# An early-fusion model of two layers on one core: stacked logits in layer two, split-fp16 projections in layer one

## What was changed

In layer two the high and low parts of the keys and of the queries are written to DRAM, and read back by three copies each so that one head has its 16 rows three times below each other, 48 rows: keys as (high, high, low), queries as (high, low, high). One product over 48 rows per head, 164 columns wide, then gives what three products over 128 rows gave for up to three heads. This holds for all eight sequences; the block matrix, its zeros and its mask are gone. The projections of the next sequence move one to three units earlier in the step. In layer one GpSimd splits the weights once and the normalized tokens in every step in fp16 parts, and each projection becomes three fp16 products.

```diff
-        kb = [ednf[:, i * KC * HH * T:(i + 1) * KC * HH * T].bitcast(f16).rearrange("p (k c h t) -> p k c h t", k=2, c=KC, h=HH) for i in range(2)]
...
+        ROWS = 3 * HD
+        KST, QST = range(2)
+        stack = [[ednf[0:ROWS, (2 * i + x) * KC * HH * T // 2:(2 * i + x + 1) * KC * HH * T // 2].bitcast(f16).rearrange("p (h c t) -> p h c t", h=HH, c=KC)
+                  for x in range(2)] for i in range(2)]
...
+        x0p = spare[1][:, X0:X0 + KC * T].bitcast(f16).rearrange("p (k c t) -> p k c t", k=2, c=KC)
...
+        kq_dram = nc.dram_tensor("keys_queries", (2, HH, HD, 2, KC * T), f16, kind="Internal").ap()
...
-            def key_blocks(b):
-                sp.wait_ge(s_k1p, b + 1)
-                since(sp, s_sps, NU1 * (b - 1))
-                for n in range(HH):
-                    rows = slice(n * HD, (n + 1) * HD)
-                    sp.dma_start(kblocks[b % 2][rows, :, n, :], ksb1[rows, :, :]).then_inc(s_kbd, 16)
...
+            KPARTS, QPARTS = (0, 0, 1), (0, 1, 0)
+
+            def stacked(b):
+
+                since(sp, s_sps, NU1 * (b - 1))
+                sp.wait_ge(s_k1p, b + 1)
+                since(sp, s_kst, 48 * b)
+                sp.dma_start(kq_dram[KST].rearrange("h d k n -> (h d) (k n)"), ksb1[:, :, :].rearrange("p x t -> p (x t)")).then_inc(s_stkout, 16)
+                sp.wait_ge(s_stkout, 32 * b + 16)
+                for i, k in enumerate(KPARTS):
+                    sp.dma_start(stack[b % 2][KST][i * HD:(i + 1) * HD, :, :, :].rearrange("p h c t -> p h (c t)"),
+                                 kq_dram[KST, :, :, k, :].rearrange("h d n -> d h n")).then_inc(s_kst, 16)
+                sp.wait_ge(s_q1p, b + 1)
+                since(sp, s_qst, 48 * b)
+                sp.dma_start(kq_dram[QST].rearrange("h d k n -> (h d) (k n)"), q1[b % 2][:, :, :, :].rearrange("p k c t -> p (k c t)")).then_inc(s_stkout, 16)
+                sp.wait_ge(s_stkout, 32 * b + 32)
+                for i, k in enumerate(QPARTS):
+                    sp.dma_start(stack[b % 2][QST][i * HD:(i + 1) * HD, :, :, :].rearrange("p h c t -> p h (c t)"),
+                                 kq_dram[QST, :, :, k, :].rearrange("h d n -> d h n")).then_inc(s_qst, 16)
...
             def keys(b):
                 since(pe, s_vsb, b)
+                pe.wait_ge(s_xTp1, b + 1)
                 for o in range(KC):
                     for c in range(KC):
-                        last = mm(bank[2][:, o * T:(o + 1) * T], wk[:, c, o * P:(o + 1) * P], xnT[:, c, :],
-                                  start=(c == 0), stop=(c == KC - 1))
+                        for i, (kw, kx) in enumerate(PRODUCTS):
+                            last = mm(bank[2][:, o * T:(o + 1) * T], wkp[:, c, o * P:(o + 1) * P, kw], x0p[:, kx, c, :],
+                                      start=(c == 0 and i == 0), stop=(c == KC - 1 and i == 2))
...
-            def logits1(b, p, u, first):
+            def logits1(b, p, u):
                 half, t, n, w = UNITS1[u]
                 if u == 0:
-                    pe.wait_ge(s_q1p, b + 1)
-                if first and u % (NU1 // 2) == 0:
-                    pe.wait_ge(s_kb, 2 * half + 2)
-                elif u == 0:
-                    pe.wait_ge(s_kbd, 16 * HH * b)
+                    pe.wait_ge(s_kst, 48 * (b + 1))
+                    pe.wait_ge(s_qst, 48 * (b + 1))
                 since(pe, s_min, NU1 * b + u - 1)
-                for i, (kw, kx) in enumerate(PRODUCTS):
-                    last = mm(bank[4 + u % 2][0:TT, 0:w * T], q1[p][:, kw, half, t * TT:(t + 1) * TT], kb[p][:, kx, half, n:n + w, :],
-                              start=(i == 0), stop=(i == 2))
+                for i in range(w):
+                    last = mm(bank[4 + u % 2][0:TT, i * T:(i + 1) * T], stack[p][QST][:, n + i, half, t * TT:(t + 1) * TT],
+                              stack[p][KST][:, n + i, half, :], start=True, stop=True)
                 last.then_inc(s_sps, 1)
...
                     if not final:
-                        if u == 4:
+                        if u == 3:
                             turn1(b + 1)
+                        elif u == 5:
+                            keys1(b + 1)
                         elif u == 6:
-                            keys1(b + 1)
-                        elif u == 9:
                             queries1(b + 1)
...
+            def token_parts(b, c):
+                pool.wait_ge(s_xT, b + 1)
+                since(pool, s_v, b)
+                c(g.tensor_copy(x0p[:, 0, :, :], xnT[:, :, :]))
+                g.tensor_tensor(x0p[:, 1, :, :], xnT[:, :, :], x0p[:, 0, :, :], ALU.subtract).then_inc(s_xTp1, 1)
...
                 pool.wait_ge(s_qe, b + 1)
                 g.tensor_tensor(qb[p][:, 1, :, :], qe[:, 1:2, :].to_broadcast([P, GH, T]),
                                 gmask[:, :].unsqueeze(2).to_broadcast([P, GH, T]), ALU.mult).then_inc(s_qb1, 1)
+                if b + 1 < B:
+                    token_parts(b + 1, Chain(pool, gch, 18 + 7 * b + 6))
```

More of the change, by code:

```diff
@@ L78, in early_fusion_kernel @@
         ident = sb("ident", [P, P])
-        hmask = sb("hmask", [P, HH])
         gmask = sb("gmask", [P, GH])
@@ L244, in early_fusion_kernel @@
         ednf = edn[:, :, :].rearrange("p j n -> p (j n)")
-        kb = [ednf[:, i * KC * HH * T:(i + 1) * KC * HH * T].bitcast(f16).rearrange("p (k c h t) -> p k c h t", k=2, c=KC, h=HH) for i in range(2)]
-        kblocks = [ednf[:, i * KC * HH * T:(i + 1) * KC * HH * T].bitcast(f16).rearrange("p (x h t) -> p x h t", x=2 * KC, h=HH) for i in range(2)]
+        ROWS = 3 * HD
+        KST, QST = range(2)
+        stack = [[ednf[0:ROWS, (2 * i + x) * KC * HH * T // 2:(2 * i + x + 1) * KC * HH * T // 2].bitcast(f16).rearrange("p (h c t) -> p h c t", h=HH, c=KC)
+                  for x in range(2)] for i in range(2)]
         hid.append(ednf[:, 0:FFC * GN].rearrange("p (j n) -> p j n", j=FFC))
@@ L264, in early_fusion_kernel @@
         xnTp = xnT[:, :, :].rearrange("p c t -> p (c t)").bitcast(f16).rearrange("p (k c t) -> p k c t", k=2, c=KC)
+        X0 = KC * GH * T
+        x0p = spare[1][:, X0:X0 + KC * T].bitcast(f16).rearrange("p (k c t) -> p k c t", k=2, c=KC)
         b2c = sb("b2c", [P, KC])
-        heads = sb("heads", [P, HH, T], f16)
         xpart = [tiles[:, (2 + i) * KC * GN:(3 + i) * KC * GN].bitcast(f16).rearrange("p (k c n) -> p k c n", k=2, c=KC) for i in range(2)]
@@ L280, in early_fusion_kernel @@
         s_xTp1 = sem("xT1_parts")
-        s_q1ps, s_k1ps, s_v1ps, s_q1, s_k1, s_v1, s_kb, s_q1p, s_k1p, s_kbd, s_kz, s_hb = [sem(n) for n in ("q1_ps", "k1_ps", "v1_ps", "q1_sb", "k1_sb", "v1_sb", "k1_masked", "q1_parts", "k1_parts", "k1_blocks_in", "k1_buffers", "h_biased")]
+        s_q1ps, s_k1ps, s_v1ps, s_q1, s_k1, s_v1, s_stkout, s_q1p, s_k1p, s_kst, s_qst, s_hb = [sem(n) for n in ("q1_ps", "k1_ps", "v1_ps", "q1_sb", "k1_sb", "v1_sb", "rows1_out", "q1_parts", "k1_parts", "k1_stacked", "q1_stacked", "h_biased")]
         s_sps, s_min, s_p, s_ptps, s_pv1 = [sem(n) for n in ("logits1_ps", "logits1_sb", "probs", "probsT_ps", "pv1_ps")]
@@ L414, in _ @@
                 store(2 * i + 1, 1)
-            def key_blocks(b):
+            KPARTS, QPARTS = (0, 0, 1), (0, 1, 0)
+            def stacked(b):
+                since(sp, s_sps, NU1 * (b - 1))
                 sp.wait_ge(s_k1p, b + 1)
-                since(sp, s_sps, NU1 * (b - 1))
-                for n in range(HH):
-                    rows = slice(n * HD, (n + 1) * HD)
-                    sp.dma_start(kblocks[b % 2][rows, :, n, :], ksb1[rows, :, :]).then_inc(s_kbd, 16)
-            sp.wait_ge(s_kz, 2)
-            key_blocks(1)
-            key_blocks(2)
+                since(sp, s_kst, 48 * b)
[11 more added lines that the diff above has]
+                                 kq_dram[QST, :, :, k, :].rearrange("h d n -> d h n")).then_inc(s_qst, 16)
+            stacked(0)
+            stacked(1)
+            stacked(2)
             for b in range(B):
@@ L428, in _ @@
                 if b + 3 < B:
-                    key_blocks(b + 3)
+                    stacked(b + 3)
             for b in range(B):
@@ L484, in queries @@
                     for c in range(KC):
-                        last = mm(bank[0][:, o * T:(o + 1) * T], wq[:, c, o * P:(o + 1) * P], xnT[:, c, :],
-                                  start=(c == 0), stop=(c == KC - 1))
+                        for i, (kw, kx) in enumerate(PRODUCTS):
+                            last = mm(bank[0][:, o * T:(o + 1) * T], wqp[:, c, o * P:(o + 1) * P, kw], x0p[:, kx, c, :],
+                                      start=(c == 0 and i == 0), stop=(c == KC - 1 and i == 2))
                 last.then_inc(s_q, 1)
@@ L492, in values @@
                     for c in range(KC):
-                        last = mm(bank[2][0:TT, t * D:(t + 1) * D], xnT[:, c, t * TT:(t + 1) * TT], wv[:, c, :],
-                                  start=(c == 0), stop=(c == KC - 1))
+                        for i, (kw, kx) in enumerate(PRODUCTS):
```

(71 more changed lines are left out.)

## What the kernel has to compute

```python
def _L0_attn_ref(x, q_w, k_w, v_w, o_w, ...):
    q = (x @ q_w.T).reshape(Bx, Tx, H, E)      # H = 16 heads, E = 16
    k = (x @ k_w.T).reshape(Bx, Tx, H, E)
    v = (x @ v_w.T).reshape(Bx, Tx, H, E)
    ...
def _L1_attn_ref(x, qkv_w, qkv_b, out_w, out_b, decay_alpha):
    qkv = x @ qkv_w.T + qkv_b
    ...
    logits = jnp.einsum('bhqd,bhkd->bhqk', q, k) / SCALE
    logits = logits - alpha[:, None, None] * dist[None]
    attn = jax.nn.softmax(logits, axis=-1)
    out = jnp.einsum('bhqk,bhkd->bhqd', attn, v)
    ...
h = h + _L0_attn_ref(_layernorm(h, axis=-1), ...)
h = h + _L0_ffn_ref(_layernorm(h, axis=-1), ...)
h = h + _L1_attn_ref(_layernorm(h, axis=-1), ...)
h = h + _L1_ffn_ref(_layernorm(h, axis=-1), ...)
```

## The kernel as it stood

| what | value |
|---|---|
| median of three runs | 582.48 us (581.35 to 582.78) |
| the profiled execution | 582.05 us, span 580.2 us |
| busy | TensorE 526.4 us (91%), VectorE 377.4 (65%), ScalarE 336.2 (58%), GpSimd 240.4 (41%) |
| layer one's attention, keys product to keys product | 65.49 to 81.47 us |
| layer two's attention, about | 320 to 504 us |
| all logits products of layer two, line 803 | 288, 69.4 us |
| masking of the first keys on VectorE, line 1876 | 2.02 and 1.59 us |
| a copy of key blocks, 20.5 KB, x56 | 1.9 us from issue to landing |
| GpSimd's longest wait at the start, before line 1967 | 18.8 us |
| granted TensorE clock, mean | 0.975 |

### Its profile

The page is one execution under the profiler, slowest core; times in us unless marked ns, Lnnn a source line. Parts: engine busy times, 40 slices in busy tenths (PEclk is TensorE's granted clock), DMA queues, the critical chain, the costliest instruction groups (busy, mean ns, idle before and its releaser), DMA issues.

```text
span 580.2 us, 14052 instructions
## 1 busy us (share of the span) xinstructions
PE 526.4 (91%) x4608; PEld 390.3 (67%) x4609; DVE 377.4 (65%) x1247; ACT 336.2 (58%) x1019; POOL 240.4 (41%) x252
## 2 busy tenths in 40 slices
PE   6679999999898999999989788999999999889996
PEld 4567777777565676667766565777777777656774
DVE  0456677765366894445534777888888887648753
ACT  2466787865250653333322397888888888747330
POOL 4164566645002464697518874463552030012000
PEclk9789999999798999999999999999999999898999
DMA  7346100000391125122111110111110000000002
GB/s 227 101 129 228 50 25 24 23 24 24 108 407 57 46 85 206 64 72 73 45 44 48 29 38 18 34 42 29 29 46 17 12 16 21 2 25 1 7 28 60
DMA packets 25346, 37.20 MB, mean 64 GB/s; under 512 B 8654, under 2 KB 19638, under 8 KB 24446
## 3 DMA queue, kind: packets, MB, share of 16 engines
q1 hardware_dynamic: 19580, 21.36, 12.0%
q0 software_dynamic: 2880, 6.82, 4.2%
q10 hardware_dynamic: 2836, 8.37, 4.0%
HBM read 26.19 MB, written 6.36 MB: 56 GB/s over the span
## 4 chain that ended last, share of the span: by engine, by line
PE 58%; DVE 13%; ACT 8%; issue 7%; DMA 7%; SPq 4%; DVEq 0%; ACTq 0%
PE pair L803 6%; PE pair L966 5%; PE pair L686 5%; PE bank L813 4%; PE bank L703 4%; ACT eup L1287 3%; DMA tiles<-in_edn 3%; PE bank L633 3%; DMA h<-in_txt 3%; PE bank L539 2%; DVE eup L1736 2%; PE pair L865 2%; PE pair L843 2%; PE pair L514 2%; PE bank L933 2%
## 5 line engine op out<-in xcount | busy, mean ns | idle before, releaser
L1287 ACT ACTIVATE eup<-eup,mn 82x164 f32<-82x164 f32 x256 | 107.8, 423 | 32.4 <-DVE mn L1736 32.1
L1736 DVE CUSTOM_DVE_ANT_0 eup<-pair,qb 82x164 f32<-82x164 f32 x256 | 69.9, 319 | 18.6 <-PE pair L803 18.0
L803 PE MATMUL pair<-edn,eup 128*82 128x492 f16 (+1 forms) x288 | 69.4, 350 | 4.4 <-DVE h L1548 3.2
L813 PEld LDWEIGHTS bank<-ident,eup 82*82 82x82 f32 x512 | 44.2, 121 | 29.0 <-ACT eup L1287 14.2
L813 PE MATMUL bank<-ident,eup 82*82 82x82 f32 x512 | 53.2, 237 | 9.9 <-ACT eup L1287 5.7
L1287 ACT ACTIVATION_READ_ACCUMULATOR eup<-eup,mn 82x1 f32 x256 | 48.4, 189 | 0.0
L686 PE MATMUL pair<-eup,tiles 128*128 (+1 forms) x252 | 45.5, 326 | 0.0
L2068 POOL DMA_INDIRECT tiles<-routed_out,slot x32 | 32.0, 1001 | 27.8 <-DMA routed_out<-tiles 19.2
L514 PE MATMUL pair<-qb,eup 64*82 64x164 f32 x384 | 39.8, 318 | 3.3 <-ACT eup L1084 2.8
L1455 DVE COPY_PREDICATED eup<-cmask,pair 82x656 f32<-82x656 int32 x32 | 29.1, 909 | 19.9 <-PE pair L514 19.1
L803 PEld LDWEIGHTS pair<-edn,eup 128*82 128x82 f16 x288 | 29.5, 117 | 18.2 <-issue 4.2
(11 more groups left out here) (288 smaller groups left out, 1303.3 us busy)
## 6 DMA issues: line engine op xcount, KB each, us to landing
eup<-in_eup ACTq DMA_DIRECT2D x4, 1536.0 KB, 11.4
routed_out<-tiles SPq DMA_DIRECT2D x28, 128.0 KB, 1.7
x2T<-x2Ts SPq DMA_DIRECT2D x15, 164.0 KB, 2.3
eup<-in_w SPq DMA_DIRECT2D x2, 1024.0 KB, 8.2
eup<-in_edn SPq DMA_DIRECT2D x2, 768.0 KB, 10.3
tiles<-in_edn SPq DMA_DIRECT2D x2, 768.0 KB, 14.8
rows_in<-x2s SPq DMA_DIRECT2D x8, 160.0 KB
out<-h SPq DMA_DIRECT2D x8, 160.0 KB
```

What stands on the lines that cost most here:

```text
L803: last = mm(bank[4 + u % 2][0:TT, 0:w * T], q1[p][:, kw, half, t * TT:(t + 1) * TT], kb[p][:, kx, half, n:n + w, :], start=(i == 0), stop= ...
L813: last = nc.tensor.transpose(bank[6 + u % 2][0:TT, (kt * w + i) * TT:(kt * w + i + 1) * TT], ring[u % 4][0:TT, i, kt * TT:(kt + 1) * TT], ...
L1287: ins = acte(ring[u % 4][0:TT, i, :], ring[u % 4][0:TT, i, :], ACT.Exp, scale=-1.0, bias=mn[:, col:col + 1], accum_out=rsum[p][:, col:col ...
L1736: ins = v.tensor_tensor_reduce(out=ring[u % 4][0:TT, i, :], in0=bank[4 + u % 2][0:TT, i * T:(i + 1) * T], in1=fade[t][:, half * HH + n + i ...
```

## Forecast, written ahead of the run

TensorE was taken to bound layer two, then ScalarE and VectorE in turns; 582.5 - 11 (six steps) - 1 (first step perhaps) + 2.5 (layer two's start) - 3.5 (layer one) = about 569.5 us, range 560 to 578.

## On the chip

Slower: a run takes 13.5% more time than it did.

The kernel takes 664.16 us (656.85 to 666.42) against 582.63 us, a ratio of 1.135 (1.128 to 1.142): 81.5 us slower. The profiled execution took 656.85 us with a span of 655.1, at a mean granted TensorE clock of 0.816, where it was 0.975. The time before is that of four executions now. In some executions of these kernels, the one before included, the granted clock was lower and the time longer (up to 754.99 us at a mean of 0.653); they are left out of the times, ratios and intervals here.

The account below looks back on a forecast made before the run.

Parts of the forecast that it names:

- TensorE sets the pace of layer two before the change: Layer two, old kernel: TensorE busy 21.4 us of a 22.1 us steady step, against 19.2 for ScalarE and 19.0 for VectorE.
- The price of the new logits: Layer two: 32 products of 164 columns at 81 ns take 2.6 us a step instead of about 6.6.
- a step falls to 20.3 us: Layer two: TensorE falls to some 17.4 us; alternating ScalarE and VectorE hold the step; about 11 us gained over six steps.
- The start of layer two: First batch: keys make two round trips through DRAM, so logits start about 4 us later; freed VectorE work leaves 2.5 us cost.
- the legs: Layer two's start: the single legs of the two round trips through DRAM, put at some 2 us each.
- The one way to a slower kernel that was named: Layer two: copies and store waits exceed 9 us a batch, steps wait 2 to 3 us, about 588 us; slower: chance 0.09.
- The gain of 3.5 us in layer one: Layer one: key and query projections as three fp16 products save 0.6 us a step, some 3.5 us over six.

## Afterwards

### Why the prediction was wrong

The main cause of the slowdown is TensorE's clock, through the rows of the new products. The changed kernel took 664.16 us for 582.63. With its products over 48 rows TensorE is at the lower clock, 0.5, for most of layer two's attention, although it is busy there for 178.9 of 187.3 us. Laying the same products over 128 rows, 80 of them zeros, took the kernel to 627.23 us; with every product issued three times the kernel took 719.77 us over 48 rows and 622.99 us over 128, where the clock of the same 30 us window was 0.50 and 1.00. The six steps from the second key projection of layer two to the last, in the trace of each kernel:

| logits products | kernel, us | six steps, us | one step, us | TensorE busy in the six, us | granted clock |
|---|---|---|---|---|---|
| before: three over 128 rows for up to three heads | 582.63 | 133.8 | 22.3 | 126.5 | 1.00 |
| the change: one a head, 48 rows | 664.16 | 187.3 | 31.2 | 178.9 | 0.61 |
| three a head, 48 rows | 719.77 | 251.6 | 41.9 | 251.0 | 0.51 |
| three a head, 128 rows | 622.99 | 159.0 | 26.5 | 138.4 | 0.94 |
| one a head, 128 rows | 627.23 | 163.2 | 27.2 | 139.4 | 0.75 |
| the change and one wide product a unit | 648.87 | 181.2 | 30.2 | 174.0 | 0.73 |

The rows alone gave back 37 of the 81.5 us, and no kernel with the stacked logits came within 40 us of the time before. With the clock nearly back a step still took 26.5 us for 22.3; about half of this difference is TensorE idle (20.6 us in six steps for 7.3). This second loss is seen, but not traced to one part of the change.

The Trainium skill, TensorE: Matmul & The Clock Gate, Part 1, says that the gate's ratio is set by how busy TensorE has been recently, and in the part on HAM oscillation that idle gaps bring it down. Here the clock was at 0.50 also from 500 to 580 us, where TensorE shows 80.0 us busy, so idle time does not explain it, and the measurement decides: the same products three times a head went with a clock of 0.51 over 48 rows, TensorE busy for 251.0 of 251.6 us, and with 0.94 over 128 rows, TensorE busy for 138.4 of 159.0 us.

Point by point:

- That TensorE sets the pace of layer two before the change was right: it was busy for 21.4 of the 22.1 us of a step.
- The price of the new logits, 81 ns a product and 2.6 us a step in place of 6.6, was the step that failed. It was taken from a projection over 128 rows at the full clock, and the sum had no term for the clock: it was taken to stay. At the full clock three new products took 0.34 us (0.24 forecast, 0.62 before), so the price was also low by itself; at half clock they took 0.56 us, and with them all else on TensorE slowed: the key projection of layer two to 1.64 us from 0.97, the transposes from 53.2 to 82.2 us in all, the products with the values from 21.2 to 34.5.
- That a step falls to 20.3 us, held by ScalarE and VectorE, failed with it: it took 31.2 us. It would probably have missed without the loss of clock too: in the kernel with each product three times over 128 rows a step at the full clock took 26.0 us with TensorE busy for 22.0, VectorE for 20.2 and ScalarE for 19.4. The idle time of TensorE there was mostly in waits for ScalarE, some in waits for the stacked copies. The projections that moved to earlier places in the step may be behind it as well as the copies; they were not tried apart, and no run had one product a head with the full clock throughout.
- The start of layer two was priced at 2.5 us and cost 6.1 or somewhat more (25.7 us for 19.6 from the first key projection of layer two to the second, which now comes a unit earlier). The waits of 4.8 us for the stacked queries and 5.1 us for the shared experts' sums are there, partly at half clock. Of the legs, with 2 us assumed for each, the store took 2.0 us and a load 2.7, median. They are eight copies a sequence, as many as the old key blocks took (56 for seven sequences, not sixteen each as said ahead). The Trainium skill, DMA: Bandwidth & Descriptors, Anatomy of one DMA, puts the fixed cost of a DMA on GpSimd's path at about 2.0 us and says that waiting for the write receipt is most of it. These copies, issued by SyncE, agree in size; what the time is spent on no run here shows.
- The one way to a slower kernel that was named, a wait of 2 to 3 us a step for the stacked queries and 588 us, is not how the kernel got slower. In the changed kernel that wait was met once, 4.8 us in all; that the slow work of TensorE gave the copies the time they need is likely, not shown. With one product a head over 128 rows, at a clock of 0.75, it does appear in the steps, 5.7 us in four waits from 344 to 531 us.
- The gain of 3.5 us in layer one didn't come: with layer one's projections changed alone the kernel took 585.41 us against 582.95. TensorE's busy time from 60 to 145 us fell from 80.8 to 75.8 us, but four steps took 63.5 us for 64.0, and TensorE's wait for ScalarE's copies of the scores rose from 1.4 to 7.5 us.
- An idle TensorE at the start of layer two as the cause is excluded: with its two waits there filled by wide products over 128 rows the clock was 1.00 from 320 to 340 us and 0.50 from 380 to 400, and the kernel took 669.35 us.

### What to carry to other kernels

Packing the same sums into fewer and shorter products took two things from TensorE here, time and rows in use, and with the second went the clock of everything around them. Before pricing new products by old ones, compare rows and columns as well as lengths, and ask what the rest of the stage (here transposes of 82 by 82 and products of 32 columns) will be left with: whether it holds the clock without the removed products was not known before the change, and here it did not. Where the clock is at stake, rows of zeros are an easy test. The clock is then not the only question: with it nearly back, a step of this kernel was still 4 us longer than before, and half of that was TensorE idle.

### What was not expected of the hardware

Busy time of TensorE in the trace doesn't tell whether it keeps its clock: 25.0 of 25 us and 80.0 of 80 us busy went with 0.50 (395 to 420 us and 500 to 580 us of the changed kernel), 24.5 of 30 us with 1.00 (each product three times over 128 rows). Rows that hold only zeros count as rows: with each product three times, laying the 48 rows out over 128 took the clock of the window from 430 to 460 us from 0.50 to 1.00 and the kernel from 719.77 to 622.99 us. Extra products whose result nobody reads made the kernel faster: 96 wide ones over 128 rows took it from 664.16 to 648.87 us, and the mean clock from 0.816 to 0.870.
